# The attention stage of a three-stage graph kernel: eight batches in a loop, or all 64 written out

## The chip, the cores and the metric

The kernel runs on one core of a Trainium2 chip. Times are device microseconds (us) of one execution of the whole program. Engines are named as in the profile: PE (TensorE matmul) and PEld (its weight loads), DVE (VectorE), ACT (ScalarE), POOL (GpSimd), SP (SyncE, which here only issues DMAs).

## What is computed

There are 64 batches (graphs) of 128 nodes with 384 features. Three stages follow each other:

```python
x = _layernorm(x + graph_conv(x, adj))      # two layers of a graph convolution
# then a transformer layer, with the same adj as a bias on the scores:
q, k, v = split_heads(x @ wq + bq), split_heads(x @ wk + bk), split_heads(x @ wv + bv)   # 8 heads of 48
scores = jnp.einsum('bhqd,bhkd->bhqk', q, k) * scaling + adj[:, None]
ctx = jnp.einsum('bhij,bhjd->bhid', softmax(scores), v)
x2 = _rmsnorm(x + ctx @ wo + bo, alpha1, gamma1)
ff = jax.nn.silu(x2 @ w1 + b1) @ w2 + b2
x = _layernorm(x + _rmsnorm(x2 + ff, alpha2, gamma2))
```

The matmuls of the projections are done in three passes, each operand being split into a high and a low part (high by high, high by low, low by high), so as to keep float32 accuracy.

## The kernel before, in words

`phase_graph_conv` (from line 26), `phase_attention` (from line 776) and `phase_feed_forward` (from line 1278) run one after the other. Each holds one program for each engine in a block of its own, and the engines of a block are kept in step by semaphores alone, each counting how often a thing was done. Intermediate results go through x1 and x2 in HBM.

In the attention stage the order of the work is written out by hand as a software pipeline. A function `step(n)` on each engine does what belongs to step n, and that is a different piece for several batches at once. On PE (lines 1205 to 1273) a step has, in this order: the scores of batch n (lines 1178 to 1192, L1188 and L1191 in the profile); the product of the probabilities with v of batch n-2 (L1219); the transposes of the input of batch n+8 (L1230); the transposes of the context of batch n-3 (L1238); the transposes of the probabilities of batch n-1 (L1249); a product for q or k of the next group of four batches (L921 to L923 into b_p_qk); v of batch n+4 (the same lines into b_p_x); the output projection of batch n-3 (into b_p_o); and in two of four steps a second product for q or k. So steps alternate between a shorter and a longer one, and two of them make a unit that repeats.

ACT (lines 1046 to 1085) takes the exponentials and copies and splits results out of PSUM. DVE (lines 1104 to 1164) adds the bias to the scores, takes maxima and the low parts. POOL (lines 999 to 1015) adds rows and takes the power for the norm. SP (lines 959 to 989) issues the loads of x1, adj and the weights of the next stage and the stores of x2, the loads some steps ahead of their use.

What goes over the batches is `steps` (lines 899 to 906), the same on all five engines. The steps -8 to 7 are written out, since the pipeline fills there. Then comes a loop over i = 1 to 5 whose body holds eight steps (PERIOD is 8), for batches 8 to 47. The steps 48 to 67 are written out again (the last four batches of work, TAIL, and the loads of the next stage's weights at steps 56 to 67 lie there). Within the loop a semaphore is waited for at a value worked out from i in a register, and the addresses of SP's DMAs are worked out in registers too. In the written-out steps both are constants. The class `Item` (lines 864 to 882) holds a step's number as i * 8 + off; with i = 0 it is a constant. After the last step of its body each engine has one conditional branch back to the top of the body, at line 902 in the profile. The two other stages have loops of their own: line 177 (graph convolution, four batches in a body, 14 times) and line 1388 (feed-forward, eight batches in a body, 6 times).

Of the kernel before, what the change touches and what calls it, by code (L numbers as in the profile page):

```python
# [775 lines left out]
def phase_attention(nc, ident, exponent, x_ring, x2_out, s_x1_in, x1_stores, s_x2_in, s_store, x1, adj, w_split,  # L776
# [8 lines left out]
    PERIOD = 2 * GB  # L785
# [7 lines left out]
    with ExitStack() as ctx:  # L793
# [90 lines left out]
        def wait(eng, s, value):  # L884
            if not isinstance(value, int) or value > 0:
                eng.wait_ge(s, value)
# [9 lines left out]

        LEAD, TAIL = 8, 4

        def steps(eng, step):
            for n in range(-LEAD, PERIOD):  # L900
                step(Item(0, n))
            with eng.Fori(1, n_batch // PERIOD - 2) as i:
                for off in range(PERIOD):
                    step(Item(i, off))
            for n in range(n_batch - 2 * PERIOD, n_batch + TAIL):
                step(Item(0, n))

        def next_group(n):
# [19 lines left out]
        def w1_piece(j):  # L928
            k, c = divmod(j, COLS)
            c = slice(c * NT, (c + 1) * NT)  # L930
            return w1[k][:, c], w1_hi[:, k, c], w1_lo[:, k, c]

        def piece_at(n):

            j = n.no - (n_batch - PERIOD) if n.static else -1
            return j if 0 <= j < N_PIECE else None

        with nc.Block() as block:

            @block.sync  # L940
            def _(sp):
                sp.dma_start(rows[:, :, :], rows_at).then_inc(s_small, 16)
                for a in range(2):
                    for t in range(T):
                        of = bqk[a, t % 2]
                        sp.dma_start(b_qk[32 * t:32 * t + 32, a, 0:W], of[0:32, t // 2::2],
                                     allow_slow_non_contiguous=True).then_inc(s_small, 16)
                        for w in range(W):
                            r = 32 * t + 16 * w
                            pair = 2 * w + t // 2  # L950
                            sp.dma_start(b_qk[r:r + 16, a, W:W + 1], of[32:DH, pair:pair + 1],
                                         allow_slow_non_contiguous=True).then_inc(s_small, 16)
                for b in range(GB):
                    sp.dma_start(adj_in[0][:, b, :], adj[b]).then_inc(s_adj[0], 16)

                for s, value in x1_stores:
                    sp.wait_ge(s, value)

                def step(n):
                    j = n.plus(9)  # L960
                    if j.exists and not (j.static and j.no < XR):

                        wait(sp, s_t, j.no - XR + 1)
                        sp.dma_start(x_in[j.off % XR][:, :], x1[j.no]).then_inc(s_x[j.off % XR], 16)
                    j = n.plus(5)
                    if j.exists and not (j.static and j.no < GB):

                        wait(sp, s_logit, (j.no - PERIOD + 1) * W)
                        sp.dma_start(adj_in[j.par][:, j.sub, :], adj[j.no]).then_inc(s_adj[j.par], 16)
                    if n.exists:  # L970

                        wait(sp, s_xbo, n.no - 1)
                        sp.dma_start(x_res[n.odd][:, :], x1[n.no]).then_inc(s_xr[n.odd], 16)
                    j = n.plus(-4)
                    if j.exists:
                        sp.wait_ge(s_x2, j.no + 1)
                        sp.dma_start(x2[j.no], x2_out[j.odd][:, :]).then_inc(s_store[j.odd], 16)
                    k = n.no - (n_batch - XR) if n.static else -1
                    if 0 <= k < XR:

                        sp.wait_ge(s_store[k % 2], 16 * (k // 2 + 1))
                        sp.wait_ge(s_t, n_batch)
                        sp.dma_start(x_in[k][:, :], x2[k]).then_inc(s_x2_in, 16)

                    pieces = (0, 1) if piece_at(n) == 0 else (piece_at(n.plus(1)),) if piece_at(n) else ()
                    for j in pieces:
                        if j is not None:
                            wait(sp, s_wlo, j - 1)
                            sp.dma_start(w1_raw[j % 2][:, :], w1_piece(j)[0]).then_inc(s_wload[j % 2], 16)

                steps(sp, step)

            @block.gpsimd
            def _(pool):
                for v in v_sb:
                    pool.memset(v[:, :, DH:VC], 1.0).then_inc(s_ones, 1)
                pool.wait_ge(s_small, N_SMALL)

                def step(n):
                    j = n.plus(-2)  # L1000
                    if j.exists:
                        pool.wait_ge(s_xr[j.odd], j.over(2) * 16 + 16)

                        wait(pool, s_y, j.no - 1)
                        pool.tensor_tensor(x_bo[j.odd][:, :], x_res[j.odd][:, :], rows[:, 0, :],
                                           ALU.add).then_inc(s_xbo, 1)
                    j = n.plus(-4)
                    if j.exists:

                        pool.wait_ge(s_ms, j.no + 1)  # L1010
                        pool.tensor_tensor(r_rms[:, :], mean_sq[:, :], exponent[:, :], ALU.pow).then_inc(s_rms, 1)  # L1011

                        pool.wait_ge(s_z, j.no + 1)
                        wait(pool, s_store[j.odd], j.over(2) * 16)
                        pool.tensor_tensor(x2_out[j.odd][:, :], z[:, :], rows[:, 2, :], ALU.add).then_inc(s_x2, 1)  # L1015

                steps(pool, step)

            @block.scalar
            def _(act):  # L1020
# [25 lines left out]
                def step(n):  # L1046
# [36 lines left out]
                    if j is not None:  # L1083
                        act.wait_ge(s_wload[j % 2], 16 * (j // 2 + 1))
                        act.activation(w1_piece(j)[1], w1_raw[j % 2][:, :], ACT.Copy).then_inc(s_whi, 1)

                steps(act, step)

            @block.vector
            def _(dve):  # L1090
# [13 lines left out]
                def step(n):  # L1104
# [56 lines left out]
                    if j is not None:  # L1161
                        dve.wait_ge(s_whi, j + 1)
                        _, hi, lo = w1_piece(j)
                        dve.tensor_tensor(lo, w1_raw[j % 2][:, :], hi.bitcast(F32), ALU.subtract).then_inc(s_wlo, 1)
# [6 lines left out]
                for w in range(W):  # L1171
                    dve.tensor_tensor(half_bias[:, w:w + 1], half_mask[:, w:w + 1], b_qk[:, 1, W:W + 1],
                                      ALU.mult).then_inc(s_half, 1)
                steps(dve, step)

            @block.tensor
            def _(pe):
# [94 lines left out]
                    if group_exists(n) and n.sub in SECOND_PROD:  # L1272
                        product(n, SECOND_PROD[n.sub])

                steps(pe, step)


def phase_feed_forward(nc, ident, exponent, x_ring, s_x2_in, x2_stores, x1, x2, w1_split, b1, w2, rows_ff, out, n_batch, S, D, F):
# [520 lines left out]
```

## Time and profile before

| | us |
|---|---|
| median of 3 runs | 2519.65 (2516.35 to 2520.41) |
| the profiled execution, its own time | 2522.71 |
| its span, first to last instruction | 2521.0 |
| stretch of graph convolution before attention (to about 951) | 951 |
| attention, from the first scores (1002.8) to 1655.5 | 653 |
| feed-forward, from about 1674 | 847 |

The mean TensorE clock granted over the span is 0.982 of full speed (full speed is 2.4 GHz, half speed 1.2 GHz). The span is the time between the first and the last instruction, and 1.7 us lie outside it. Busy time of an engine is the time in which it had an instruction under way; time of one instruction in a row of a group is a mean or a median. "issue" as the reason of an idle stretch means that nothing which the profile shows was waited for.

### The profile page before, as it was taken

To read this page: it belongs to the slowest core of one execution; us is meant where nothing else is said; L and a number is where in the kernel's file an instruction comes from. 1 tells how busy PE (TensorE), PEld (TensorE's weight loads), DVE (VectorE), ACT (ScalarE), POOL (GpSimd) and SP (SyncE) were. 2 spreads that over 40 slices of the span, in tenths; PEclk is the share of its full clock that TensorE was granted. 3 is DMA by queue.
4 is the path that set the end of the run, shared out by engine and by line. 5 is a ranking of instruction groups with operands and counts; after the bars stand their busy time and mean duration, and the time that the engine had idled before them with its cause. 6 is when DMAs were issued, how large, how long until landed. Compare 5 with 4: busy or idle time off the path is not lost. (4 is left out here: it accounts for less than half of the span.)

```text
span 2521.0 us, 50738 instructions
## 1 busy us (share of the span) xinstructions
PE 2423.8 (96%) x16672; PEld 2217.8 (88%) x16672; DVE 1707.0 (68%) x4566; ACT 1122.6 (45%) x2588; POOL 1090.2 (43%) x1199
## 2 busy tenths in 40 slices
PE   7999999999999995999999999979999999999997
PEld 7999999999999984888888888869999999999997
DVE  7999999999999982554555555653555555555555
ACT  4555555555555552565555555542222222222221
POOL 4666666666666671122222222250343334333344
PEclk9999999999999997999999999989999999999999
DMA  4111111111111112121222122240111111111110
GB/s 153 46 47 43 45 49 42 45 49 45 44 46 45 49 41 81 40 64 58 61 65 64 57 71 64 73 152 13 54 48 50 37 50 47 41 49 37 56 45 25
DMA packets 105577, 138.15 MB, mean 55 GB/s; under 512 B 11504, under 2 KB 102128, under 8 KB 105456
## 3 DMA queue, kind: packets, MB, share of 16 engines
q1 hardware_dynamic: 105456, 136.43, 17.1%
q8 instruction: 89, 1.46, 0.2%
q14 instruction: 32, 0.26, 0.0%
HBM read 98.64 MB, written 37.75 MB: 54 GB/s over the span
## 5 line engine op out<-in xcount | busy, mean ns | idle before, releaser
L1508 ACT ACTIVATE c_hid<-c_p_f,c_b_col 128x512 f32<-128x512 f32 x192 | 132.5, 690 | 512.2 <-PE c_p_f L1647 506.3
L1554 DVE CAST c_hid_hi<-c_hid 128x512 fp32r<-128x512 f32 x192 | 105.4, 549 | 317.0 <-ACT c_hid L1508 317.0
L1664 PE MATMUL c_p_f<-c_w_hi,c_hid_hi 128*128 128x384 f32 x768 | 259.0, 337 | 4.7 <-DVE c_hid_lo L1556 4.7
L1665 PE MATMUL c_p_f<-c_w_lo,c_hid_hi 128*128 128x384 f32 x768 | 259.1, 337 | 0.0
L1666 PE MATMUL c_p_f<-c_w_hi,c_hid_lo 128*128 128x384 f32 x768 | 257.9, 336 | 0.0
L1645 PE MATMUL c_p_f<-c_xT_hi,k_w_hi 128*128 128x512 f32 x576 | 232.8, 404 | 1.2 <-DVE c_xT_lo L1540 1.2
L1647 PE MATMUL c_p_f<-c_xT_hi,k_w_lo 128*128 128x512 f32 x576 | 227.5, 395 | 0.0
L1646 PE MATMUL c_p_f<-c_xT_lo,k_w_hi 128*128 128x512 f32 x576 | 226.1, 392 | 0.0
L1456 POOL TENSOR_TENSOR c_r_rms<-c_mean_sq,k_exponent 128x1 f32<-128x1 f32 x64 | 49.1, 768 | 407.5 <-DVE c_mean_sq L1573 407.5
L1011 POOL TENSOR_TENSOR b_r_rms<-b_mean_sq,k_exponent 128x1 f32<-128x1 f32 x64 | 35.2, 550 | 299.0 <-DVE b_mean_sq L1137 299.0
L1025 ACT ACTIVATE b_prob<-b_prob,b_neg_max 128x128 f32<-128x128 f32 x512 | 162.0, 391 | 1.0 <-DVE b_neg_max L1098 1.0
L1556 DVE TENSOR_TENSOR c_hid_lo<-c_hid,c_hid_hi 128x512 fp32r<-128x512 f32 x192 | 157.6, 821 | 6.6
L1092 DVE SCALAR_TENSOR_TENSOR b_prob<-b_p_sp,b_adj_in 128x512 f32<-128x512 f32 x128 | 82.5, 686 | 112.4 <-PE b_p_sp L1191 109.6
L1664 PEld LDWEIGHTS c_p_f<-c_w_hi,c_hid_hi 128*128 128x128 f32 x768 | 144.6, 188 | 13.1 <-DVE c_hid_lo L1556 5.8
L311 POOL TENSOR_TENSOR a_rstd<-a_var_eps,k_exponent 128x1 f32<-128x1 f32 x128 | 70.7, 552 | 195.9 <-DVE a_var_eps L529 195.9
L1665 PEld LDWEIGHTS c_p_f<-c_w_lo,c_hid_hi 128*128 128x128 f32 x768 | 144.6, 188 | 8.7
L442 ACT ACTIVATE a_hl_hi<-a_hl 128x384 fp32r<-128x384 f32 x128 | 67.3, 526 | 189.6 <-DVE a_hl L564 189.6
L1666 PEld LDWEIGHTS c_p_f<-c_w_hi,c_hid_lo 128*128 128x128 f32 x768 | 144.7, 188 | 0.0
L194 PE MATMUL a_p_hs<-a_w_hi,a_hT_hi 128*128 128x384 f32 x384 | 140.4, 366 | 0.0
L1146 DVE TENSOR_TENSOR b_v<-b_p_x,b_rows 128x384 f32<-128x384 f32 x64 | 35.7, 558 | 150.6 <-PE b_p_x L923 150.6
L1015 POOL TENSOR_TENSOR k_x_out<-b_z,b_rows 128x384 f32<-128x384 f32 x64 | 65.5, 1024 | 164.8 <-DVE b_z L1152 164.8
L357 POOL TENSOR_TENSOR a_hl_lo<-a_hl,a_hl_hi 128x384 fp32r<-128x384 f32 x128 | 130.7, 1021 | 12.7 <-ACT a_hl_hi L442 12.7
(205 smaller groups left out, 7740.2 us busy)
## 6 DMA issues: line engine op xcount, KB each, us to landing
x_scratch<-k_x_out SPq DMA_DIRECT2D x128, 192.0 KB, 1.9
c_x_in<-x_scratch SPq DMA_DIRECT2D x32, 768.0 KB, 4.5
k_x_ring<-x_scratch SPq DMA_DIRECT2D x68, 192.0 KB, 2.5
a_xT_in<-in_x_T_dram SPq DMA_DIRECT2D x64, 192.0 KB, 2.6
k_x_ring<-in_x_dram SPq DMA_DIRECT2D x64, 192.0 KB, 2.3
b_x_res<-x_scratch SPq DMA_DIRECT2D x64, 192.0 KB, 2.6
out_dram<-c_o_out SPq DMA_DIRECT2D x64, 192.0 KB, 1.9
a_adj_in<-in_adj_dram SPq DMA_DIRECT2D x64, 64.0 KB, 2.0
```

Source lines behind the costliest of these rows:

```text
L194: eng.matmul(out, a_hi, b_hi, start=start, stop=False)
L357: pool.tensor_tensor(hl_lo[:, :], hl[:, :], hl_hi[:, :].bitcast(F32), ALU.subtract).then_inc(s_hl_lo, 1)
L1025: e = act.activation(prob[n.odd][:, w, t, :], prob[n.odd][:, w, t, :], ACT.Exp, bias=neg_max[n.odd][:, w * T + t:w * T + t + 1])
L1508: act.activation(hid[:, :], p_f1[par][:, :], ACT.Silu, bias=b1_col[:, f:f + 1]).then_inc(s_silu, 1)
L1554: dve.tensor_copy(hid_hi[par][:, :], hid[:, :]).then_inc(s_hid_hi, 1)
L1556: dve.tensor_tensor(hid_lo[par][:, :], hid[:, :], hid_hi[par][:, :].bitcast(F32), ALU.subtract).then_inc(s_hid_lo, 1)
L1645: pe.matmul(p_f1[par][:, :], w1_hi[:, k, c], xT_hi[p][:, k, :], start=(k == 0), stop=False)
L1646: pe.matmul(p_f1[par][:, :], w1_hi[:, k, c], xT_lo[p][:, k, :], start=False, stop=False)
L1647: mm = pe.matmul(p_f1[par][:, :], w1_lo[:, k, c], xT_hi[p][:, k, :], start=False, stop=(k == KC - 1))
L1664: pe.matmul(p_f2[b][:, 0:D], hid_hi[par][:, c], w2_hi[:, f, :], start=(f == 0), stop=False)
L1665: pe.matmul(p_f2[b][:, 0:D], hid_hi[par][:, c], w2_lo[:, f, :], start=False, stop=False)
L1666: mm = pe.matmul(p_f2[b][:, 0:D], hid_lo[par][:, c], w2_hi[:, f, :], start=False, stop=(f == FC - 1))
```

## The change

The loop is taken out. `steps` now calls `step(Item(0, n))` for n from -8 to 67 in plain Python, so the program of each engine has all 76 steps written out in a line. No operation, no tile, no buffer, no wait and no order of work on any engine is changed. Waits at a value from a register become waits at a constant, and SP's addresses become constants. `steps` no longer needs the engine as an argument, which is the rest of the diff (one call on each of the five engines, of which two are shown).

```diff
@@ -896,13 +896,8 @@
 
         LEAD, TAIL = 8, 4
 
-        def steps(eng, step):
-            for n in range(-LEAD, PERIOD):
-                step(Item(0, n))
-            with eng.Fori(1, n_batch // PERIOD - 2) as i:
-                for off in range(PERIOD):
-                    step(Item(i, off))
-            for n in range(n_batch - 2 * PERIOD, n_batch + TAIL):
+        def steps(step):
+            for n in range(-LEAD, n_batch + TAIL):
                 step(Item(0, n))
 
         def next_group(n):
@@ -988,7 +983,7 @@
-                steps(sp, step)
+                steps(step)
...
@@ -1272,7 +1267,7 @@
-                steps(pe, step)
+                steps(step)
```

## Rows read from the trace of the kernel before

**Rows 1.** From the page: busy time, share of the span and instructions of each engine

```profile
PE 2423.8 (96%) x16672; PEld 2217.8 (88%) x16672; DVE 1707.0 (68%) x4566; ACT 1122.6 (45%) x2588; POOL 1090.2 (43%) x1199
```

**Rows 2.** Windows (from:to, length, busy and count by engine, clock, DMA share, GB/s)

```profile
185.45:243.12 57.67, 57.36 (x342) 54.24 (x342) 53.64 (x177) 32.08 (x77) 37.24 (x40) 1.00 0.15 45
...
1002.82:1655.50 652.68, 634.11 (x6789) 564.43 (x6788) 361.58 (x744) 371.45 (x924) 156.25 (x180) 0.98 0.21 63
...
1994.03:2096.56 102.53, 102.53 (x530) 93.04 (x529) 56.77 (x120) 25.21 (x48) 37.91 (x40) 1.00 0.14 46
```

**Rows 3.** Windows of eight batches each, from the scores of batches 8, 16, ... 48

```profile
1077.17:1159.60 82.43, 81.28 (x878) 72.80 (x877) 46.79 (x97) 47.94 (x119) 21.78 (x26) 1.00 0.22 66
1159.60:1247.43 87.83, 84.88 (x877) 75.96 (x877) 46.40 (x96) 47.44 (x119) 20.42 (x25) 0.96 0.21 62
1247.43:1334.13 86.70, 83.29 (x876) 74.59 (x877) 46.31 (x96) 47.85 (x119) 20.88 (x25) 0.98 0.21 62
1334.13:1421.85 87.72, 84.76 (x876) 75.97 (x877) 46.39 (x96) 47.34 (x118) 20.25 (x24) 0.96 0.21 62
1421.85:1507.12 85.27, 83.24 (x876) 74.60 (x876) 45.77 (x96) 47.67 (x118) 19.96 (x25) 0.98 0.21 63
1507.12:1588.33 81.21, 81.21 (x878) 72.79 (x877) 46.21 (x96) 47.39 (x118) 20.72 (x25) 1.00 0.21 64
```

**Rows 4.** Windows: two written-out steps, and six steps inside the loop

```profile
1036.57:1056.87 20.30, 20.30 (x220) 18.20 (x219) 11.56 (x24) 11.47 (x29) 4.43 (x6) 1.00 0.15 44
1176.44:1237.34 60.90, 60.90 (x658) 54.60 (x657) 34.66 (x72) 35.25 (x88) 15.52 (x18) 1.00 0.23 68
```

**Rows 5.** Timeline of PE at the first branch back (start, length, idle before)

```profile
1158.10 0.34 PE L923 MATMUL b_p_o<-k_wo_hi,b_cT_lo 128*128 128x384 f32 x1
1159.60 0.50 PE L1188 MATMUL b_p_sp<-b_k,b_q 32*128 32x128 f32 x8 [1.16 <-issue]
1159.92 0.39 PE L1191 MATMUL b_p_sp<-b_k,b_q 32*128 32x128 f32 x5
1162.35 0.38 PE L1191 MATMUL b_p_sp<-b_k,b_q 32*128 32x128 f32 x2 [2.04 <-issue]
```

**Rows 6.** PE's sequencer at lines 902, 177 and 1388: ns min/median/max

```profile
L902 PEldq ALU_OP  x5: 32/32/32, 1155.2 to 1503.9; - x5
L902 PEldq COMPARE_BRANCH  x5: 76/3736/3970, 1155.3 to 1504.0; - x5
...
L177 PEldq COMPARE_BRANCH  x14: 76/208/238, 127.7 to 878.0; - x14
...
L1388 PEldq COMPARE_BRANCH  x6: 76/208/227, 1891.5 to 2404.2; - x6
```

**Rows 7.** PE's waits from 1002 to 1655: total us, times, longest

```profile
PE b_p_sp L1191 <- issue: 8.7, 4, 2.3
...
PE b_p_sp L1188 <- issue: 3.8, 4, 1.2
```

**Rows 8.** Windows in which the granted clock stood at half

```profile
1162.80:1169.60 6.80, 6.80 (x64) 6.29 (x57) 4.32 (x9) 1.90 (x3) 0.55 (x1) 0.50 0.07 24
1251.60:1255.00 3.40, 3.40 (x40) 3.31 (x37) 2.90 (x7) 0.90 (x2) 0.00 (x0) 0.50 0.16 58
...
sum 20.40, PE 20.14 PEld 19.14 DVE 14.35 ACT 4.60 POOL 0.55; mean PE 5.04 PEld 4.78 DVE 3.59 ACT 1.15 POOL 0.14
```

**Rows 9.** Windows at half clock where attention hands over to feed-forward

```profile
1668.00:1681.60 13.60, 7.77 (x26) 6.21 (x25) 4.83 (x9) 4.07 (x7) 2.56 (x3) 0.50 0.51 182
```

**Rows 10.** DMA queues from 1159.6 to 1247.4, 1507.12 to 1588.33, 200 to 800

```profile
q8 instruction: 10, 0.16, 0.8%
...
q8 instruction: 7, 0.11, 0.6%
q14 instruction: 2, 0.02, 0.1%
...
q1 hardware_dynamic: 24048, 27.34, 15.0%
```

More of the change, by code:

```diff
@@ L1015, in step @@
                         pool.tensor_tensor(x2_out[j.odd][:, :], z[:, :], rows[:, 2, :], ALU.add).then_inc(s_x2, 1)
-                steps(pool, step)
+                steps(step)
             @block.scalar
@@ L1085, in step @@
                         act.activation(w1_piece(j)[1], w1_raw[j % 2][:, :], ACT.Copy).then_inc(s_whi, 1)
-                steps(act, step)
+                steps(step)
             @block.vector
@@ L1173, in _ @@
                                       ALU.mult).then_inc(s_half, 1)
-                steps(dve, step)
+                steps(step)
             @block.tensor
@@ L1273, in step @@
                         product(n, SECOND_PROD[n.sub])
-                steps(pe, step)
+                steps(step)
 def phase_feed_forward(nc, ident, exponent, x_ring, s_x2_in, x2_stores, x1, x2, w1_split, b1, w2, rows_ff, out, n_batch, S, D, F):
```

## The prediction

> **What bounds the kernel now.** I began with the head of the page: PE is busy for 2423.8 of 2521.0 us and the next engine, DVE, for 1707.0 [rows 1]. So the question for any edit is what PE waits for in the stretch concerned. The second view is windows by stage. One pass of the loop of the graph convolution and one of the feed-forward have PE busy for 57.36 of 57.67 us and 102.53 of 102.53, at full clock; attention, which the change touches, has PE busy for 634.11 of 652.68 us, at a mean clock of 0.98 [rows 2]. It is the one steady stage in which PE stands idle, and in which the clock isn't whole.
>
> The third view cuts attention at the scores of every eighth batch [rows 3]. Batches 48 to 55 are written out already, and take 81.21 us, PE busy for all of them. The same eight batches' work in the loop (876 to 878 matmuls each time) takes 82.43, 87.83, 86.70, 87.72 and 85.27 us. Is it the work in the loop that is slower, say because of waits on registers? Two steps written out take 20.30 us and six in the middle of a pass take 60.90, three times that, with PE busy in all of it in both [rows 4]. So the body itself runs at the speed of written-out code, bound by PE, and the whole excess sits where one pass goes over to the next.
>
> The timeline there shows it [rows 5]. PE's last matmul of a pass starts at 1158.10; the first one of the next at 1159.60, after 1.16 us idle with nothing waited for; 13 matmuls later PE is idle for 2.04 us more. The branch itself is the cause that the rows name: on PE's sequencer the branch of line 902 takes 3736 ns in the median, 3970 at most, and 76 the fifth time, when it falls through [rows 6]. PE's branches of the two other stages take 208 ns in the median. What differs is the size of the body. A pass in attention has some 877 matmuls and as many weight loads, one in the graph convolution 342 and in feed-forward 530 of each [rows 2, 3]. And the queue that brings PE's instructions, q8, moves 10 blocks in a pass of attention, whereas from 200 to 800 us the data queue, q1, is the only one with packets: the smaller body is never fetched again [rows 10]. The large one doesn't fit in what PE keeps, so the top of the body must be fetched when it branches there, and the block behind it too: the second idle.
>
> The branch lasts 3.5 us or more but PE stands only 1.16 us, since matmuls already queued go on. The second stall finds the queue empty.
>
> **The parts and their cost.** (a) The four taken branches on PE go. Idle before L1188 is 3.8 us in total and before L1191 8.7 us, four times each: 12.5 us [rows 7]. PE is the bound, so all of it is on the path.
>
> (b) The clock. After each pair of stalls the granted clock stands at 0.50 (1.2 in place of 2.4 GHz) for 6.8 or 3.4 us, 20.4 us in all, PE busy in 20.14 of them [rows 8]. Between these, in and outside the loop, it is 1.00 [rows 4]. Work at half speed costs half of its time, 10.2 us. If the stalls cause the drops, this goes too. The first drop starts at 1162.80, 0.4 us behind the second stall's end at 1162.35 [rows 5, 8], the other three between 0.3 us ahead of it and 1.2 us behind, and batches 48 to 55, without a branch, have none [rows 3].
>
> (c) The sum from the other side: five passes take 82.43 + 87.83 + 86.70 + 87.72 + 85.27 = 429.95 us; five times the written-out 81.21 is 406.05; the difference is **23.9 us** [rows 3]. (a) and (b) make 22.7 of it; the 1.2 left, 0.3 at each branch, is by my reading time in which the modelled end of the last matmul, 0.34 us long [rows 5], still counts as busy though the next one would have started sooner. I take 23.9, since it needs no model of ends.
>
> (d) Registers become constants, on all engines. The six steps within the loop cost exactly what written-out ones do [rows 4], so I take 0. PE's work hides it: PE's sequencer runs ahead of its array. The bound on the side of a gain: some 40 values a pass (an estimate, five for each step) at the 32 ns that such a register instruction takes on PE's sequencer [rows 6] are 1.3 us, 6.4 us in five passes. The bound on the other side is 0.
>
> (e) Straight code has to be fetched as well. On PE that is no more than now: 7 blocks for eight batches written out against 10 in a pass [rows 10]. Does crossing into a new block stall PE? In 81.21 us with 7 blocks PE is idle for 0 us [rows 3, 10], so 0; the nearest row from the other side is the second stall, 2.04 us [rows 5], and I keep it for a rival, since it comes right after a jump. The other four engines' code, which sits still during the loop, is now fetched: 2 packets on q14 for eight batches written out [rows 10], some 10 to 13 in all. PE was idle for 0 us there too. Their price is 0, hidden by the idle time of engines that are at most 57% busy there (46.21 of 81.21 us on DVE) [rows 3]; without that cover it would be up to 2.04 us each.
>
> (f) SP issues the same DMAs in the same order; no transfer is moved past another, no buffer comes free in another order. The stage as a whole runs 5% denser, as it does in batches 48 to 55, where the DMA share is 0.21 as in the loop [rows 3].
>
> (g) The handover to feed-forward keeps its work. Its half-clock stretch, 13.6 us [rows 9], may fall longer or shorter as the drops in the loop did (3.4 or 6.8) [rows 8]: half of 3.4 us either way, 1.7. I take 0.
>
> [...]
>
> **The sum.** The profiled execution took 2522.71 us, its span of 2521.0 and 1.7 around it: 2522.7 - 23.9 = 2498.8. The median of the runs shown is 3.1 lower than that execution, so it becomes 2519.65 - 23.9 = **2495.8 us**. Attention's five passes should take 406 us instead of 430.
>
> **The rivals.** *The clock drops stay* (they come from the mix of small matmuls, not the stalls). For it: three of four start only 0.4 to 1.2 us after the stall. Against: the same small matmuls run at 1.00 in every other batch. Then only 23.9 - 10.2 = 13.7 us go: 2506.0. Chance 0.05.
>
> *The other engines' fetches show.* If each of some 13 q14 packets holds DVE or ACT so long that PE stands 1.0 us (half of the nearest row, 2.04), 13 us are given back: 2508.8. Against it stands PE's 0 idle in batches 48 to 55; for it, that only 2 packets fell there. Chance 0.04.
>
> *Nothing to gain*: the branch is as cheap as 0.2 us and the stalls have another periodic cause, such as a refill that comes every 87 us anyway. Then at most 4 x 0.2 = 0.8 us go: 2518.9. Against it, a pass of feed-forward runs for 102.53 us with PE idle for none of it [rows 2]. Chance 0.03. [...]
>
> *Slower: straight code can't be fetched ahead over such a length.* PE crosses 5 x 7 = 35 blocks in what was the loop. If each cost what the second stall does, 2.04 us, that is 71 us against 23.9 saved: 2519.65 - 23.9 + 71.4 = 2567.2. It decides from 23.9 / 35 = 0.68 us a block. Against it stand 7 blocks without idle [rows 3, 10]. Chance 0.04.
>
> **How the numbers follow.** The forecast has 0.84. Its own range: 1.7 us for the handover either way and the spread of the runs shown, 2 us either way, give 2492 to 2500. The whole range goes down by the 6.4 us of (d) to 2489, and up to the first rival, 2506. Under 0.2%, 5 us, counts as no change, about what a measurement of this kernel can tell apart. Faster: 0.84 + 0.05 + 0.04 = 0.93; same 0.03; slower 0.04.
>
> **What would show it.** No idle over 0.5 us before L1188 and L1191 on PE; every window of eight batches from batch 8 to 55 at 81.2 us and clock 1.00; q8's blocks on the page down by some 12, q14's packets up by 10 to 13; all counts of operations the same. Wrong would be: half-clock stretches in the middle of attention; new idle of 2 us about every 11.6 us on PE; a period over 20.3 us for two steps; or a change in the two other stages.

## The result, and the profile after

The changed kernel takes 2495.21 us in the median of 4 runs (2493.34 to 2496.41), the kernel before 2519.35 (2516.35 to 2520.41): a ratio of 0.9902, with a 95% interval of 0.989 to 0.9914. The forecast was 2495.8. The profiled execution took 2494.59 us, its span is 2492.9.

The page of the kernel after, busy time by engine and the queues that bring instructions; [rows 1] answers to the first line:

```profile
PE 2409.6 (97%) x16672; PEld 2206.3 (89%) x16672; DVE 1707.1 (68%) x4566; ACT 1121.4 (45%) x2588; POOL 1090.8 (44%) x1199
...
q8 instruction: 77, 1.26, 0.2%
q14 instruction: 42, 0.34, 0.0%
```

The counts of operations are those of before. PE's busy time is 14 us shorter though it does the same work, which is what time at half clock looks like in this view: it counts as busy (20.14 of the 20.40 us in [rows 8]). The page of before has q8 at 89 and q14 at 32.

Windows of eight batches of the kernel after, from batch 8 to 55, which answer to [rows 3]; all six are alike to 0.01 us in PE, and three stand here:

```profile
1075.45:1156.65 81.20, 81.20 (x877) 72.79 (x876) 46.22 (x96) 47.40 (x118) 20.75 (x25) 1.00 0.23 66
1156.65:1237.85 81.20, 81.20 (x877) 72.79 (x876) 46.22 (x96) 47.39 (x118) 20.75 (x25) 1.00 0.22 66
...
1400.25:1481.45 81.20, 81.20 (x877) 72.80 (x876) 46.22 (x96) 47.39 (x118) 20.75 (x25) 1.00 0.22 66
```

PE's waits of the kernel after from 1001 to 1630 us, all of them, which answer to [rows 7]:

```profile
PE b_p_o L916 <- DVE b_cT_lo L1128: 5.1, 4, 1.3
PE b_p_sp L1244 <- DVE b_prob L1087: 1.0, 1, 1.0
```

Neither line is one of the scores (L1183 and L1186 now). The same two waits, 5.1 and 1.0 us, are in the kernel before; they belong to filling and emptying the pipeline. Five passes of 429.95 us have become 5 x 81.20 = 406.0, 23.95 us less.

The two profiled executions differ by 28.1 us in span, 4.1 more than that. The scores of batch 8 start at 1075.45 in place of 1077.17, 1.7 us that lie ahead of anything that changed. The other 2.4 us lie behind the last scores, at the handover. There PE's clock stood at half for 13.6 and 6.8 us before and stands so for 10.2 and 3.4 us now:

```profile
1642.10:1652.30 10.20, 4.95 (x20) 4.07 (x18) 3.66 (x8) 2.58 (x6) 2.61 (x4) 0.50 0.30 96
1666.00:1669.40 3.40, 2.98 (x9) 2.98 (x10) 2.26 (x3) 0.69 (x1) 3.40 (x4) 0.51 0.14 46
```

PE was busy for 13.05 us of such time before and is for 7.93 here; half of the difference is 2.6 us. In the other kernels below these stretches vary in the same way from one to the next: e1 and e9, in which PE's steps are written out too, have 13.6 and 6.8 us, as the kernel before. So this part isn't put down to the change.

### The profile page after: what moved, and what is told of

The parts are those of the page before. It is cut to its first block and busy times, and to the rows that moved or that the text cites. A ratio compares the mean times of both kernels' runs of the same rounds, so it can differ in the third digit from the quotient of the medians.

```text
span 2492.9 us, 49738 instructions
## 1 busy us (share of the span) xinstructions
PE 2409.6 (97%) x16672; PEld 2206.3 (89%) x16672; DVE 1707.1 (68%) x4566; ACT 1121.4 (45%) x2588; POOL 1090.8 (44%) x1199
## 5 line engine op out<-in xcount | busy, mean ns | idle before, releaser
L194 PE MATMUL a_p_hl<-a_w_hi,a_hT_hi 128*128 128x384 f32 x384 | 131.4, 342 | 4.8 <-DVE a_w_lo L223 4.1
```

The source lines that it names most:

```text
L194: eng.matmul(out, a_hi, b_hi, start=start, stop=False)
```

## The experiments

The prediction left open whether the other engines' loops matter, whether the clock falls because PE stands, and why the branch is dear. All twelve kernels are timed against the kernel before on the same chip. Four of them came first, on who pays and what the branch waits for.

**e1: only PE written out.**

```diff
         def steps(eng, step):
+            if eng is nc.tensor:
+                for n in range(-LEAD, n_batch + TAIL):
+                    step(Item(0, n))
+                return
             for n in range(-LEAD, PERIOD):
```

> Only PE's program of the attention stage is written out; DVE, ACT, POOL and SP keep the loop over eight batches. Theory (the cost is the refetch of PE's code at its branch back, and the half clock behind it): all of the gain comes, about 2495.5 us, 24 us under the kernel before; batches 8 to 47 take 406 us; no half clock between 1000 and 1600 us; q8 at 77 blocks, q14 at 32 as before. Rival 1 (register waits and branches of the other engines carry part of it): 2500 to 2515 us. Rival 2 (fetching the other engines' straight code costs something in the changed kernel): under 2494 us.

Measured: 2496.34 us against 2521.07, ratio 0.9904 (0.9887 to 0.992). Its page has q8 as in the changed kernel and q14 about as before (32), so q8 brings PE's code and q14 that of the others:

```profile
q8 instruction: 77, 1.26, 0.2%
q14 instruction: 33, 0.26, 0.0%
```

PE alone brings the change's whole gain.

**e2: only PE keeps the loop** (the condition turned round).

> The reverse: only PE keeps the loop, the other four engines are written out. Theory: nothing of the gain, 2519 us plus or minus 2, four branches of 3.5 to 4.0 us on PE's sequencer, four half-clock stretches of 3.4 or 6.8 us. Rival 1 (the other engines carry part of it): 2500 to 2515 us.

Measured: 2520.96 us against 2521.07, ratio 1.0001 (0.9992 to 1.0011), with PE's branches at 3.5 to 4.0 us and four half-clock stretches. PE's waits from 1100 to 1500 us, all of them (L1192 and L1195 are the scores here):

```profile
PE b_p_sp L1195 <- issue: 9.6, 4, 2.6
PE b_p_sp L1192 <- issue: 3.6, 4, 1.1
```

Registers, branches and straight code on the four other engines cost and bring nothing that can be measured. The two together exclude the rival of the prediction in which the fetches of the other engines show.

**e3: the branch announced.** The loop of before on all engines; on PE the top of the body carries one instruction that names the branch's target ahead of time.

```diff
-            with eng.Fori(1, n_batch // PERIOD - 2) as i:
+            with nc.Fori(1, n_batch // PERIOD - 2, engines=bass.OrderedEngineSet([eng.engine]),
+                         hint_back_edge=(eng.engine == nc.tensor.engine)) as i:
```

> [...]
```profile
L902 PEldq COMPARE_BRANCH  x5: 80/2106/2531, 1153.1 to 1491.2; - x5
```

```profile
PE b_p_sp L1192 <- issue: 6.6, 4, 2.0
```

The idle time ahead of the first part of the scores is gone, the second stall is still there, and with it three half-clock stretches of 3.4 us. This is the expectation's middle case, put at 2510 us; the branch itself fell to 2.1 us in the median, and not under 1 us as its first case had it. The trace has the instruction, as BRANCH_PREFETCH_HINT, at the top of each of the five passes, 36 to 45 ns long:

```profile
L902 PEldq BRANCH_PREFETCH_HINT  x5: 36/40/45, 1071.9 to 1408.7; - x5
```

That the code at the target is fetched early shows in q8. In the kernel before the taken branches start at 1155.3, 1243.3, 1329.8 and 1418.0 and last 3.5 to 4.0 us; q8 (in windows of 0.1 us) has a packet 0.1 to 0.7 us ahead of each start, and a second one at 1156.3, 1244.8, 1330.7 and 1419.0, 0.9 to 1.5 us behind it, while the branch is under way. In e3 they start at 1153.1, 1236.0, 1321.0 and 1406.1 and last 1.8 to 2.5 us, and the second packet is missing: there is one at 1152.5, 1235.3, 1320.4 and 1406.3, from 0.7 us ahead of the start to 0.2 behind it, and the next comes 0.6 to 1.2 us after the branch has ended. So what the branch waits for is on its way before it or at its start. The first stall goes when the fetch is announced, so it is a wait for the code at the branch's target, and the second is another thing. What the second waits for this run doesn't show; e10 and e12 below bear on it.

**e4: sixteen batches in a body**, two passes for batches 8 to 39.

```diff
-            with eng.Fori(1, n_batch // PERIOD - 2) as i:
-                for off in range(PERIOD):
+            with eng.Fori(1, 5, 2) as i:
+                for off in range(2 * PERIOD):
                     step(Item(i, off))
-            for n in range(n_batch - 2 * PERIOD, n_batch + TAIL):
+            for n in range(5 * PERIOD, n_batch + TAIL):
```

> A body of sixteen batches, two passes for batches 8 to 39, on all engines; the rest written out. One taken branch on PE is left in place of four. Theory (a fixed price for each taken branch with a body too large, 4.8 to 7.0 us before): 2495.4 + 6 = 2501 us, one half-clock stretch in the middle of attention, 3.4 or 6.8 us long. Rival (the price grows with the body, as it would if the body's blocks were fetched at the branch): 2508 us or more. Rival (register waits cost on their way): 32 of 40 batches still loop, so 2514 us.

Measured: 2501.79 us, ratio 0.9923 (0.9906 to 0.9939), 5.5 us over e1 on the same chip; one taken branch of 3.4 us, one half-clock stretch of 3.4 us. The price is one for each taken branch and doesn't grow with the body.

The next four ran together. Two of them change the first stage, to see what size does.

**e5: eight batches in the body of the graph convolution**, in place of four.

```diff
-            with eng.Fori(0, n_batch // RING - 2) as i:
-                for off in range(RING, 2 * RING):
+            with eng.Fori(0, n_batch // RING - 2, 2) as i:
+                for off in range(RING, 3 * RING):
```

> The kernel before, but the loop of the graph convolution has eight batches in its body (7 passes) in place of four (14): some 680 matmuls and as many weight loads a pass on PE, less than the 877 of attention's body. Attention is as before. Theory (only the size of PE's body against what PE keeps decides): either this body fits, then PE's branches stay at about 0.2 us, q8 moves nothing from 250 to 850 us and the time is 2519 us, a microsecond or so less for seven branches fewer; or it doesn't, then six branches of 3.5 us or more and about 2519 + 6 x 5.5 = 2552 us. Rival (the number of taken branches decides, not the size): faster than before.

Measured: 2523.93 us against 2518.62, ratio 1.0018 (1.0008 to 1.0028). PE's branch is as cheap as before, but the queue of the other engines' code, silent from 250 to 850 us in the kernel before, isn't. The branches of line 177, PE's waits from 130 to 900 us, and the instruction queue from 250 to 850 us:

```profile
L177 PEldq COMPARE_BRANCH  x7: 76/208/238, 184.6 to 885.0; - x7
```

```profile
PE a_p_aT L745 <- DVE a_attn L614: 6.4, 6, 1.3
```

```profile
q14 instruction: 31, 0.25, 0.1%
```

PE waits for DVE at each of the six taken branches, for about 1.1 us. A body that PE keeps is too large for another engine. I take it for DVE, which PE waits for; no run tells DVE's code from that of ACT and POOL. The branch of DVE itself still takes 72 ns at most; the wait comes behind it. The stage got some 8 us longer (the first scores of attention start at 1010.5 in place of 1002.8); attention gave a part back: its passes took 85.5 us where those of before took 85.3 to 87.8. Its second stall comes 28 matmuls behind the top of the body, where the kernel before has 13 [rows 5], and is shorter, with 3.4 us at half clock each time:

```profile
PE b_p_sp L1191 <- issue: 6.2, 4, 1.6
PE b_p_sp L1188 <- issue: 2.8, 4, 1.0
```

**e6: twelve batches in that body** (`eng.Fori(0, 12, 3)` over `range(RING, 4 * RING)`, the rest written out).

> The same loop with twelve batches in its body (4 passes for batches 4 to 51, the rest written out): some 1020 matmuls and as many weight loads a pass, more than attention's 877. Three taken branches in place of thirteen. Theory (too large a body is fetched again at each pass): PE's three branches take 3.5 to 4.0 us each, q8 moves 10 blocks or more a pass, and the stage gets longer by 3 x (4.8 to 7.0) = 14 to 21 us: 2534 to 2540 us, if the time that the branch takes isn't hidden by PE's own idle time there (0.3 us a pass). Rival (fewer taken branches are cheaper whatever the body): 2517 us.

Measured: 2511.12 us, ratio 0.9969 (0.9957 to 0.9982). Faster than before, by more than the rival's 2517 and not for its reason. The first stage did as the theory said in kind: three branches of 3.3 to 3.5 us, 7.5 us of idle time behind them, 45 blocks on q8 from 130 to 900 us, two half-clock stretches, attention's first scores 10.5 us later. But attention, whose code was not touched, got some 20 us shorter. Windows of its passes, and PE's waits from 1160 to 1420 us:

```profile
1087.38:1169.51 82.13, 81.27 (x878) 72.81 (x877) 46.76 (x97) 47.64 (x119) 21.56 (x26) 1.00 0.22 66
1169.51:1251.32 81.81, 81.28 (x876) 72.80 (x877) 46.06 (x96) 47.49 (x118) 20.39 (x24) 1.00 0.22 66
...
1333.10:1414.94 81.84, 81.28 (x877) 72.80 (x877) 46.25 (x97) 47.56 (x118) 20.66 (x25) 1.00 0.22 66
```

```profile
PE b_p_sp L1188 <- issue: 2.5, 4, 0.9
```

```profile
L902 PEldq COMPARE_BRANCH  x5: 83/3357/3675, 1165.5 to 1493.0; - x5
```

The branch takes as long as before, PE stands 0.6 us for it on average, the second stall isn't there, and the clock stays whole. What differs for attention is only how much code lies ahead of it, so where in a fetched block its body starts. That became the theory of the last runs.

**e7 and e8: stalls without a branch.** The changed kernel, with PE made to wait for POOL at the four places (STAND is batches 16, 24, 32, 40). POOL's first operation there waits for the output projection of PE's step before. The diff is that of e8, without the line that makes the tile `probe`; e7 has one operation in place of three and no second wait.

```diff
+        s_probe = s_ones
+        STAND = (16, 24, 32, 40)
...
+                n_probe = [PERIOD]
...
                 def step(n):
+                    if n.no in STAND:
+                        pool.wait_ge(s_o, n.no - 3)
+                        for k in range(3):
+                            if n_probe[0] > PERIOD:
+                                pool.wait_ge(s_probe, n_probe[0])
+                            pool.tensor_tensor(probe[:, :], rows[:, 0, :], rows[:, 2, :], ALU.add).then_inc(s_probe, 1)
+                            n_probe[0] += 1
...
                 def scores(n):
+                    stand = STAND.index(n.no) if n.no in STAND else None
+                    if stand is not None:
+                        pe.wait_ge(s_probe, PERIOD + 3 * stand + 1)
...
                     for w in range(W):
+                        if w == 1 and stand is not None:
+                            pe.wait_ge(s_probe, PERIOD + 3 * (stand + 1))
```

> The changed kernel, no loop in attention, but PE waits ahead of the scores of batches 16, 24, 32 and 40 for one small operation on POOL (1.0 us) that starts when PE's last matmul of the step before is done: four stalls of about 1.2 to 1.4 us, without any branch or fetch. Leaves nothing out. Theory (the clock falls because PE stands, and a stall this short alone is not enough): 2495.3 + 4 x 1.3 = 2500.5 us, clock 1.00 throughout attention. Rival (any stall at this place brings the drop): four half-clock stretches and 2507 to 2512 us.

> The changed kernel with both stalls of the branch put back without branch or fetch: PE waits for one small operation of POOL ahead of the scores of batches 16, 24, 32 and 40 (about 1.2 us), and for two more (2.1 us) between the two halves of those scores. Theory (the drop of the clock comes from PE standing): the half-clock stretches come back, 3.4 or 6.8 us each, and with 4 x 3.4 = 13.7 us of stalls the time is near that of the kernel before, 2516 to 2521 us. Rival (the drop comes with the fetch or the branch, not the stall): clock 1.00 and 2495.3 + 13.7 = 2509 us.

Measured: e7 2504.7 us, ratio 0.994 (0.9924 to 0.9957); e8 2517.07 us, ratio 0.9994 (0.9984 to 1.0003). Windows of two passes of e7, then of e8, and PE's waits of e8 from 1100 to 1430 us:

```profile
1243.41:1327.93 84.52, 82.86 (x877) 74.34 (x877) 46.29 (x96) 47.48 (x118) 21.51 (x26) 0.98 0.21 64
1327.93:1410.86 82.93, 81.27 (x877) 72.80 (x877) 46.19 (x96) 47.37 (x118) 21.51 (x26) 1.00 0.21 65
```

```profile
1245.41:1333.15 87.74, 84.67 (x877) 75.80 (x877) 46.29 (x96) 47.56 (x118) 23.48 (x27) 0.96 0.20 61
1333.15:1419.35 86.20, 83.12 (x877) 74.42 (x877) 46.29 (x96) 47.47 (x118) 23.49 (x27) 0.98 0.21 62
```

```profile
PE b_p_sp L1199 <- POOL b_probe L1004: 12.3, 8, 1.7
```

With 12.3 us of stalls and no branch, e8 has four half-clock stretches (17.0 us in all) and passes of 86 to 88 us: the loop of before, rebuilt without its cause. So PE standing is enough to bring the fall of the clock; no branch or fetch is needed. e7 missed both sides: its stalls were 1.65 us and not 1.3, and the clock fell behind two of four. Its four stalls and two falls are 4 x 1.73 us and twice 1.7 us, 10.3 us. The median is 10.8 us over what the written-out kernel would have there (0.9902 x 2518.62 = 2493.9), but the execution in the trace is the slowest of four (2502.59 to 2509.29) and lies 15.4 us over it, so that the two numbers lie close is no check of the sum.

The last four test the place of the body's first instruction.

**e10, e11, e12.** The loop of before, with the first instruction of PE's body put at a chosen slot of a block of 256. The size agrees with q8: in the kernel after it brings 35 packets, one a block, for the 8770 matmuls and weight loads of five windows (1156.65 to 1562.65), 251 for each, PE's other instructions not counted.

```diff
+            on_pe = eng.engine == nc.tensor.engine
+            with nc.Fori(1, n_batch // PERIOD - 2, engines=bass.OrderedEngineSet([eng.engine]),
+                         hint_back_edge=on_pe and False, head_slot={eng.engine: 0} if on_pe else None) as i:
```

This is e10. e12 has slot 224 in place of 0; e11 has slot 0 and `hint_back_edge=on_pe and True`, the announcement of e3. All three have one branch more on PE, on the way into the loop: it takes 0.32 us at 1073 us, makes six in their rows and has no idle time behind it.

> The kernel before with its loop over eight batches; only the place of the loop's first instruction on PE is set, to the first slot of a block of 256 instructions. In the kernel before the second stall comes 13 matmuls and 13 weight loads behind the top of the body, so the top should lie some 30 slots ahead of a block's end; in e6 (another length of code ahead) the second stall is absent. Theory (a taken branch costs 3.3 to 4.0 us of fetch, of which PE's queue hides all but 0.6 to 1.2 us; the larger part of the loss is the second block, needed too early, and the half clock that this brings): the branches on PE still take 3.3 us or more, no idle before L1191, no half clock in attention or one, each pass at 81.8 to 82.4 us, 2495.4 + 4 x 0.6 to 1.2 = 2498 to 2501 us. Rival (the body then lies within the blocks that PE keeps and isn't fetched again at all): branches of 0.2 us, 2496 us. Rival (place doesn't matter, e6's quiet attention has another reason): 2519 us.

> The control: the top of the loop at slot 224 of a block of 256 on PE, so that 32 instructions are left in the first block. Theory (the distance to the block's end makes the second stall): as the kernel before, two stalls at each branch, 1.2 and 2.0 us or so, half-clock stretches of 3.4 or 6.8 us, 2515 to 2521 us. Rival (place doesn't matter): the same time as with slot 0, whatever that is.

> Both: the top of the loop at the first slot of a block on PE, and the branch announced at the top of the body. In e3 the announcement took the first stall away (no idle before the scores' first part) and left the second (6.6 us in four). Theory: neither stall is left, passes of 81.2 us, clock 1.00 throughout attention, 2495 to 2497 us, the time of the written-out kernel with an eighth of its steps in the loop body. Rival (the announcement hides part of the fetch only): 2498 to 2501 us as with the place alone.

Measured, against 2519.91 us: e10 2498.36, ratio 0.9919 (0.9902 to 0.9935); e12 2519.78, ratio 0.9996 (0.9986 to 1.0005); e11 2495.3, ratio 0.9902 (0.9886 to 0.9919). For e10, then e12, then e11: the branch, and PE's waits from 1100 to 1500 us, of which e11 has none (L1190 and L1193 are the scores):

```profile
L903 PEldq COMPARE_BRANCH  x6: 76/3364/3447, 1073.6 to 1482.3; - x6
```

```profile
PE b_p_sp L1190 <- issue: 2.4, 4, 0.7
```

```profile
L903 PEldq COMPARE_BRANCH  x6: 83/3686/3931, 1073.4 to 1500.9; - x6
```

```profile
PE b_p_sp L1193 <- issue: 8.5, 4, 2.3
PE b_p_sp L1190 <- issue: 3.8, 4, 1.1
```

```profile
L903 PEldq COMPARE_BRANCH  x6: 80/224/322, 1073.3 to 1479.3; - x6
```

e12's second stall, 14 matmuls behind the top of the body, at the first branch:

```profile
1158.77 0.50 PE L1190 MATMUL b_p_sp<-b_k,b_q 32*128 32x128 f32 x8 [0.97 <-issue]
1159.09 0.40 PE L1193 MATMUL b_p_sp<-b_k,b_q 32*128 32x128 f32 x6
1161.36 0.27 PE L1193 MATMUL b_p_sp<-b_k,b_q 32*128 32x128 f32 x1 [1.87 <-issue]
```

PE's record has 14 matmuls, 15 weight loads and one register instruction between the branch and this stall, 30 in all, where slot 224 leaves 32 to the block's end.

A pass of e10 with the branch's stall in it, at whole clock; the clock of e10 is 1.00 from 1073.6 to 1640 us too:

```profile
1239.20:1321.20 82.00, 81.39 (x878) 72.91 (x878) 46.33 (x97) 47.68 (x119) 20.67 (x24) 1.00 0.22 66
```

Slot 224 gives the kernel before to 0.1%, both stalls, 8.5 and 3.8 us, against 8.7 and 3.8 in [rows 7]. Slot 0 takes the second stall away and with it all four falls of the clock, though the branch lasts 3.4 us still. The second stall comes 13 matmuls behind the top in the kernel before, e2 and e4, 14 in e12, 28 in e5 and not at all in e10, and lasts 2.0 to 2.6, 1.9 to 2.3, 1.5 to 1.6 and 0 us there: the later it comes, the shorter it is. Of some 24 us, 21.4 (e12 less e10) hung on where the body begins. e11 has no stall, no half clock in attention and the ratio of the written-out kernel. What no expectation had for it is in its page:

```profile
q8 instruction: 49, 0.80, 0.1%
```

e10 has 85 there and the changed kernel 77. With place and announcement together the body is kept: its code isn't fetched again (q8 has no packet from 1160 to 1478 us, where e10 has 33), and the branch takes 0.22 us as those of the small bodies do. Why the place alone doesn't do that (e10 fetches nearly as much as before) wasn't tried further.

**e9: graph convolution written out too**, on top of the change (the loop replaced by `for t in range(RING, n_batch)`).

> The changed kernel with the loop of the graph convolution written out as well. PE's branches there take 0.2 us and are hidden: PE has all of 0.6 us idle at one place in 750 us. Theory (a body that PE keeps costs nothing at its branch): no gain, 2493.5 to 2496.5 us, or a loss of a few us if code for DVE (270 instructions for four batches) now has to be fetched all along. Rival (each branch costs): 13 x 0.2 = 2.6 us gained or more, 2492.6 us or less.

Measured: 2493.48 us, ratio 0.9895 (0.9878 to 0.9911), whose interval holds the changed kernel's 0.9902. PE's code queue rises from 77 blocks to 114, that of the others from 42 to 87. The interval is 8 us wide and holds both the theory's 0 and the rival's 2.6 us, so the time doesn't tell them apart. What speaks for 0 is the trace of before: PE is idle for 0.6 us in all from 130 to 900 us, once, with thirteen taken branches. Fetching all along costs nothing that this can tell.

## Why the prediction was right, and where its reasons were not

- *The sum*, (c): 23.9 us for five passes; the trace has 23.95, and the medians 24.1. The steady period of the written-out batches was the right price for the looped ones. For the profiled execution the same sum gave 2498.8, and it took 2494.59; the 4.2 us lie at the start and at the handover, where executions differ, so that the medians agree to 0.6 us is in part luck.
- *The stalls*, (a), 12.5 us, and *the clock*, (b), 10.2 us: both right, and that the second follows from the first is shown by e8. What half clock costs is in the trace of before: matmuls of 512 columns start 0.427 us apart at clock 0.50 (four steps, 1679.39 to 1681.10), which is 1.2 columns a ns, and 0.230 us apart at 1.00 (nine steps, 1950.28 to 1952.35), 2.2 a ns, so the same work takes 1.86 times as long there. With one column a cycle, an estimate from this spacing, 0.50 is the 1.2 GHz of (b), and full clock, twice that, the 2.4. The first rival, in which the drops stay, fell. That shorter stalls, in e10 and e6, leave the clock whole was not foreseen.
- *Nothing for registers and for the other engines' code*, (d) and (e): for the four other engines e2 shows 0 within 0.1% either way, and e1 has the changed kernel's gain. PE's sequencer does run ahead of its array: the first branch starts at 1155.3, 2.8 us before the pass's last matmul at 1158.10 [rows 5, 6]. PE's own registers are in e11, which has them and no stall and takes the ratio of the written-out kernel. q8 fell by 12 and q14 rose by 10, as worked out. One reading in (e) was off: the busiest of the other engines there is ACT with 47.39 of 81.21 us, 58%, and not DVE with 57%; nothing hangs on it.
- *The handover*, (g): taken at 0 with 1.7 us either way; it was 2.4 us shorter in the profiled execution, so the bound was a little narrow. It counted one half-clock stretch, of 13.6 us, and there is a second one of 6.8 us behind it; both varied.
- *Nothing to gain* fell: PE's branch in this loop takes 3.3 to 4.0 us where the code has to be fetched (the kernel before, e2, e10, e12) and 0.22 where it doesn't (e11). The straight code that was to be slower crossed 35 blocks from batch 8 to 47 (q8 from 1075.45 to 1481.45) without a stall.
- *The reading of the cause was half right.* The prediction said that the large body doesn't fit in what PE keeps, and that the second stall finds the queue empty. e11 refutes the first: the same body is kept if it begins at a block's start and the branch is announced. And the second stall isn't a part of every branch: by the place of the stall, 13 matmuls with 13 weight loads behind the top, the body began some 30 instructions ahead of a block's end; e12 rebuilds that, and e10 shows by the stall's absence that it is the place that counts. (Where the body of e6 begins isn't on record; its missing stall fits.) The number didn't depend on this, since it came from two kinds of batches in one trace; a forecast for a kernel with other code ahead of the loop would have. e6 shows by how much: 20 us of attention gone by an edit in another stage, where I had forecast 2534 to 2540 us and got 2511.

## What to carry to other kernels

Where a stage has written-out steps and looped steps of the same work, compare them in windows before asking why: the difference of their periods is what writing out brings. Then read the branch of the bounding engine: here 0.2 us went with a body that is kept and 3.3 to 4.0 us with one that is fetched, and PE's queue hid most of one such wait (a branch of 3.4 us cost PE 0.6 in e10) but not of two in a row (0.95 and 2.2 us in the mean, in the kernel before). In e6 a change of code ahead of such a loop moved it by 20 us, so an unexplained gain or loss in an untouched stage is a reason to look at its branches and granted clock. The cure needn't be to write out: a place for the body and an announced branch gave the same time.

## What of the hardware was not expected

A taken branch of PE that has to fetch takes 3.3 to 4.0 us, and costs PE between 0.6 us (e10) and, with the block behind it and the clock, 4.8 to 7.0 us (the kernel before). Two stalls, of 0.5 to 1.2 and of 1.5 to 2.6 us, with 0.7 us of work between them (1.2 us in e5), brought the granted clock down from 1.00 to 0.50 for 3.4 or 6.8 us each time, at all 17 branches of this kind. Of single stalls, those of 0.5 to 0.9 us in e6 and e10 did in none of eight, the one of 1.15 us in e3 didn't, those of 1.3 us at the end of attention in the changed kernel didn't in four cases, those of 1.65 us in e7 did in two of four, those of 1.7 to 2.0 us in e3 in three of three, and those of 2.4 to 2.6 us in the first stage of e6 in two of three; so the length alone doesn't decide. In the graph convolution a body of eight batches is kept by PE (branches of 0.21 us), while code for other engines is fetched again (31 packets from 250 to 850 us), and PE stands 1.1 us a pass waiting for DVE.
